# A graph layer in split products: the fourth chunk of Z split too, two small steps moved to ScalarE, and the last graph finished in halves

### Which function is being tuned?

```python
A1 = A2 = adj[g]
eye = I(512); shifted = roll(eye, 1, axis=0)
A = [A1, A2, shifted, A1.T, A2.T, shifted.T, eye]             # 7 relations
HW[r] = x[g] @ W[r, :128] + (W_edges[r] @ W[r, 128:])         # 128x128 weights
out = max_r(A[r] @ HW[r]) + b
y[g] = layernorm(x[g] + out)                                  # over 128 features
```

### What was edited?

All four chunks of Z are split; the chunk that was unsplit comes last, and its remainder is GpSimd's. ScalarE writes the rounded sums into `sum_parts` in one step; GpSimd only takes the remainders. ScalarE also forms variance plus epsilon and the negated mean. In the last graph Z and Y are kept by chunk, the Y relations, the last two maxima, the transposes, the residual and the statistics go in two halves of two chunks, and VectorE scales the second half without a shift. Loads of `adj` no longer wait for Z's products after graph 3.

```diff
-WHOLE_Z, SPLIT_Z = (0,), (1, 2, 3)
+SPLIT_Z = (1, 2, 3, 0)
-LAST_ON_VECTOR, LAST_ON_SCALAR = (0, 1), (2, 3)
+LAST_ON_SCALAR, LAST_ON_VECTOR = (0, 1), (2, 3)
...
+        def by_node(g, tile):
+            if g == GRAPHS - 1:
+                return tile[:].rearrange("p (k h e) -> p h k e", k=C, e=2)
+            return tile[:]
...
+        def half_bank(n, h):
+            return ((rel_ps[2], z_ps), (rel_ps[3], xt_ps))[n][h][:, half(0)]
+
+        def half_back(h):
+            return (back_ps, rel_ps[0])[h][:, half(0)].rearrange("p (j f) -> p j f", j=2)
...
 # SyncE, load_a and load_x
-                after(sp, z_mm, g - 2)
                 if g == 3:
+                    sp.wait_ge(z_mm, 1)
...
 # ScalarE
+            def round_sums(g):
+                n = 2 * C
+                for s in a_hi_done:
+                    act.wait_ge(s, g + 1)
+                act.wait_ge(at_hi_done if g else at0_done, C * max(g, 1))
+                act.wait_ge(pads_done, 5)
+                after(act, sums_tr, g - 1)
+                after(act, parts_done, g - 1)
+                parts = sum_parts[g % 2][:].bitcast(F32R).rearrange("p (b a n) -> p b a n", a=2, n=n)
+                act.activation(parts[:, :, 0, :], sums[g % 2][:].rearrange("p (a n) -> p a n", a=1).to_broadcast([P, 8, n]),
+                               ACT.Copy).then_inc(sums_hi_done, 1)
+
+            def constants(g):
+                act.wait_ge(mean_done, C * (g + 1))
+                after(act, rstd_done, g)
+                act.activation(var_eps[:], mean_var[:, :, 1], ACT.Identity, bias=eps[:, 0:1]).then_inc(var_done, 1)
+                after(act, shift_done, g)
+                act.activation(neg_mean[:], mean_var[:, :, 0], ACT.Copy, scale=-1.0).then_inc(neg_mean_done, 1)
...
                 split_z(g)
+                round_sums(g)
                 if more:
                     split_xt(g + 1)
...
                 start_max(g)
+                constants(g - 1)
                 spread_sums(g, (2, 3))
...
 # VectorE
+            def take_max_half(n, h):
...
+                dve.tensor_tensor((best_by_chunk if n else best)[:, half(h)], half_bank(n, h), best[:, half(h)], ALU.max
+                                  ).then_inc(max_done, 1)
+
+            def finish_half(h):
...
+                dve.tensor_tensor(t[:, chunks, :], half_back(h),
+                                  xb[g % 2][:, chunks, :], ALU.add).then_inc(t_done, 1)
...
+                    dve.bn_stats(stats[:, j, :], t[:, j, :]).then_inc(stats_done, 1)
...
+                    dve.bn_aggr(mean_var[:, j, :], stats[:, j, :]).then_inc(mean_done, 1)
+                dve.wait_ge(mean_done, C * g + 2 * h + 2)
+                dve.tensor_tensor(var_eps[:, chunks], mean_var[:, chunks, 1], eps[:, chunks], ALU.add).then_inc(var_done, 1)
...
-            add_residual(GRAPHS - 1)
-            statistics(GRAPHS - 1)
-            mean_and_variance(GRAPHS - 1)
+            for h in range(2):
+                take_max_half(0, h)
+                take_max_half(1, h)
+            for h in range(2):
+                finish_half(h)
...
-                dve.tensor_scalar(o[1][:, j, :], t[:, j, :], rstd[:, j:j + 1], shift[:, j:j + 1],
-                                  ALU.mult, ALU.add).then_inc(o_last_done, 1)
+                dve.tensor_scalar(o[1][:, j, :], t[:, j, :], mean_var[:, j, 0:1], rstd[:, j:j + 1],
+                                  ALU.subtract, ALU.mult).then_inc(o_last_done, 1)
...
 # GpSimd
-                pool.tensor_tensor(sums_hi[:], sums[g % 2][:], zeros[:], ALU.add).then_inc(sums_hi_done, 1)
                 pool.wait_ge(sums_hi_done, g + 1)
...
-                pool.tensor_copy(parts[:, :, 0, :],
-                                 sums_hi[:].bitcast(F32).rearrange("p (a n) -> p a n", a=1).to_broadcast([P, 8, n])
-                                 ).then_inc(parts_done, 1)
...
-                pool.tensor_tensor(var_eps[:], mean_var[:, :, 1], eps[:], ALU.add).then_inc(var_done, 1)
-                after(pool, shift_done, g)
-                pool.tensor_tensor(neg_mean[:], zeros[:, 0:C], mean_var[:, :, 0], ALU.subtract
-                                   ).then_inc(neg_mean_done, 1)
...
+                split_at(g, SPLIT_Y_GPSIMD[0])
                 split_sums(g)
-                for k in SPLIT_Y_GPSIMD:
-                    split_at(g, k)
+                split_at(g, SPLIT_Y_GPSIMD[1])
...
                     split_x(g + 1)
+                    split_a(g + 1, 2)
                 scale_and_shift(g - 1)
                 if g + 1 < GRAPHS:
-                    split_a(g + 1, 2)
                     split_a(g + 1, 3)
                     add_bias(g + 1)
+                    split_a(g + 1, 0)
...
+            pool.tensor_tensor(rstd[:, 0:2], var_eps[:, 0:2], neg_half[:, 0:2], ALU.pow).then_inc(rstd_done, 1)
...
+            pool.tensor_tensor(shift[:, 0:2], neg_mean[:, 0:2], rstd[:, 0:2], ALU.mult).then_inc(shift_done, 1)
+            pool.wait_ge(var_done, g + 2)
+            pool.tensor_tensor(rstd[:, 2:4], var_eps[:, 2:4], neg_half[:, 2:4], ALU.pow).then_inc(rstd_done, 1)
...
 # TensorE
-                for j in WHOLE_Z:
-                    op = pe.matmul(z_ps[:], xs[g % 3][:, j, :], a[g % 3][:, j, :], start=False, stop=j == WHOLE_Z[-1])
...
+                    for h in range(2):
+                        for n, r in enumerate(Y_RELS):
+                            product(half_bank(n, h), (w_hi[:, r, :], w_lo[:, r, :]),
+                                    (yt_hi[:, half(h)], yt_lo[:, half(h)]), False, True).then_inc(rel_mm, 1)
...
-            transpose_back(GRAPHS - 1)
+            for h in range(2):
+                transpose_half_back(h)
```

More of the change, by code:

```diff
@@ L110, in graph_layer @@
         o = ring("o", 2, [P, C, OUT])
-        sums_hi = sb("sums_hi", [P, 2 * C], F32R)
         sum_rows = sb("sum_rows", [P, NODES], F32R)
@@ L213, in in_chunks, with products_of, half @@
         def in_chunks(g, tile):
-            if g == 0:
+            if g in (0, GRAPHS - 1):
                 return tile.rearrange("p (k h e) -> p k h e", k=C, e=2)
             return tile.rearrange("p (h k e) -> p k h e", k=C, e=2)
+        def by_node(g, tile):
+            if g == GRAPHS - 1:
+                return tile[:].rearrange("p (k h e) -> p h k e", k=C, e=2)
+            return tile[:]
+        def products_of(g, tile):
+            if g == GRAPHS - 1:
+                return tile[:].rearrange("p (h k e) -> p h k e", k=C, e=2)
+            return tile[:]
+        def half(h):
+            return slice(h * NODES // 2, (h + 1) * NODES // 2)
+        def half_bank(n, h):
+            return ((rel_ps[2], z_ps), (rel_ps[3], xt_ps))[n][h][:, half(0)]
+        def half_back(h):
+            return (back_ps, rel_ps[0])[h][:, half(0)].rearrange("p (j f) -> p j f", j=2)
         def chunks_of(tile):
@@ L245, in load_x @@
                 after(sp, xb_done, g - 2)
-                after(sp, z_mm, g - 2)
+                if g == 3:
+                    sp.wait_ge(z_mm, 1)
                 if g in (3, 4):
@@ L300, in split_a @@
                     after(act, z_mm, g - 1)
-                    after(act, parts_done, 2 * (g - 1))
+                    after(act, parts_done, g - 1)
                 act.activation(a_hi[g % 2][:, j, :], a[g % 3][:, j, :], ACT.Copy,
@@ L331, in split_z @@
                 after(act, rel_mm, NR * g - len(Y_RELS))
-                act.activation(zt_hi[:], z_ps[:], ACT.Copy).then_inc(zt_hi_done, 1)
+                act.activation(by_node(g, zt_hi), products_of(g, z_ps), ACT.Copy).then_inc(zt_hi_done, 1)
             def split_y(g):
@@ L336, in split_y @@
                 after(act, rel_mm, NR * g)
-                act.activation(yt_hi[:], y_ps[:], ACT.Copy).then_inc(yt_hi_done, 1)
+                act.activation(by_node(g, yt_hi), products_of(g, y_ps), ACT.Copy).then_inc(yt_hi_done, 1)
             def spread_sums(g, chunks):
@@ L373, in _ @@
             split_xt(0)
+            round_sums(0)
             split_z(0)
@@ L445, in split_z @@
                 dve.wait_ge(zt_hi_done, g + 1)
-                dve.tensor_tensor(zt_lo[:], z_ps[:], zt_hi[:].bitcast(F32), ALU.subtract).then_inc(zt_lo_done, 1)
+                dve.tensor_tensor(by_node(g, zt_lo), products_of(g, z_ps), by_node(g, zt_hi).bitcast(F32),
+                                  ALU.subtract).then_inc(zt_lo_done, 1)
             def split_y(g):
                 dve.wait_ge(yt_hi_done, g + 1)
-                dve.tensor_tensor(yt_lo[:], y_ps[:], yt_hi[:].bitcast(F32), ALU.subtract).then_inc(yt_lo_done, 1)
+                dve.tensor_tensor(by_node(g, yt_lo), products_of(g, y_ps), by_node(g, yt_hi).bitcast(F32),
+                                  ALU.subtract).then_inc(yt_lo_done, 1)
             def take_max(g, q):
@@ L490, in mean_and_variance @@
                     dve.bn_aggr(mean_var[:, j, :], stats[:, j, :]).then_inc(mean_done, 1)
+            def take_max_half(n, h):
+                g = GRAPHS - 1
+                done = NR - len(Y_RELS) + len(Y_RELS) * h + n
```

(100 more changed lines are left out.)

### What does the profiler show before the change?

One profiled execution on the slowest core, in us unless ns is written; L12 is line 12 of the kernel. 1 busy time (PEld: TensorE's weight loads), 2 busy tenths in 40 slices (PEclk: granted clock), 3 DMA queues, 4 the chain that ended last, 5 costly groups with the idle time before them and its releaser, 6 DMA issues.

```text
span 219.9 us, 3892 instructions
## 1 busy us (share of the span) xinstructions
PE 205.4 (93%) x937; PEld 151.2 (69%) x937; DVE 186.9 (85%) x396; ACT 171.1 (78%) x463; POOL 175.2 (80%) x226
## 2 busy tenths in 40 slices
PE   6698989999999999999999999999999999999940
PEld 2285746777877777777777777777778777777720
DVE  3133779999999999999999999999999999999771
ACT  2485678878989888989889888989899898886601
POOL 3006959999898989898998989898998989896602
PEclk9999999999999999999999999999999999999995
DMA  5999999999799999999799999999899944101011
GB/s 181 283 210 271 319 293 266 257 284 216 214 172 240 217 205 218 190 259 235 229 173 212 222 191 236 199 254 199 230 183 233 225 102 95 51 0 48 1 48 48
DMA packets 59989, 42.37 MB, mean 193 GB/s; under 512 B 2688, under 2 KB 51712, under 8 KB 59968
## 3 DMA queue, kind: packets, MB, share of 16 engines
q1 hardware_dynamic: 42880, 32.71, 65.4%
q10 hardware_dynamic: 16960, 9.18, 22.3%
q0 software_dynamic: 128, 0.26, 0.5%
HBM read 37.94 MB, written 4.19 MB: 192 GB/s over the span
## 4 chain that ended last, share of the span: by engine, by line
PE 80%; DVE 8%; ACT 4%; DMA 3%; issue 2%; SPq 1%; POOL 1%; ACTq 0%; DVEq 0%; POOLq 0%
PE rel_ps L671 11%; PE rel_ps L673 10%; PE rel_ps L672 10%; PE y_ps L671 6%; PE y_ps L673 6%; PE y_ps L672 6%; PE z_ps L685 5%; PE z_ps L672 4%; PE z_ps L673 4%; PE z_ps L671 4%; DMA a<-in_adj_dram 3%; PE back_ps L661 3%; PE rel_ps L728 3%; DVE best L463 3%; PE xt_ps L654 3%
## 5 line engine op out<-in xcount | busy, mean ns | idle before, releaser
L561 POOL TENSOR_TENSOR a_lo<-a,a_hi 128x512 fp32r<-128x512 f32 x45 | 57.6, 1296 | 1.8 <-ACT a_hi L302 1.8
L310 ACT ACTIVATE at_hi<-at 128x512 fp32r<-128x512 f32 x60 | 37.3, 624 | 12.0 <-DVE at L430 12.0
L302 ACT ACTIVATE a_hi<-a 128x512 fp32r<-128x512 f32 x64 | 40.0, 626 | 4.7 <-DMA a<-in_adj_dram 3.9
L430 DVE STREAM_TRANSPOSE at<-blocks 128x512 f32<-128x512 f32 x60 | 39.3, 693 | 0.0
L567 POOL TENSOR_TENSOR at_lo<-at,at_hi 128x512 fp32r<-128x512 f32 x30 | 38.3, 1298 | 0.0
L463 DVE TENSOR_TENSOR best<-rel_ps,best 128x512 f32<-128x512 f32 x48 | 32.9, 686 | 3.3
L361 ACT ACTIVATE o<-t,shift,rstd 128x128 f32<-128x128 f32 x62 | 25.5, 483 | 6.8 <-POOL shift L613 6.8
L460 DVE SCALAR_TENSOR_TENSOR best<-rel_ps,c_col,best 128x512 f32<-128x512 f32 x32 | 24.0, 750 | 5.8 <-PE rel_ps L673 3.7
L671 PE MATMUL y_ps<-at_hi,x_hi 128*128 128x512 f32 x58 | 23.9, 412 | 0.3 <-DVE at_lo L436 0.3
L346 ACT ACTIVATE sum_rows<-z_ps,masks 128x128 fp32r<-128x128 f32 x64 | 20.6, 387 | 2.9 <-PE z_ps L667 2.0
L673 PE MATMUL y_ps<-at_hi,x_lo 128*128 128x512 f32 x58 | 22.7, 392 | 0.0
(11 more groups left out here) (88 smaller groups left out, 503.0 us busy)
## 6 DMA issues: line engine op xcount, KB each, us to landing
a<-in_adj_dram SPq DMA_DIRECT2D x29, 512.0 KB, 7.2
blocks<-in_adj_dram SPq DMA_DIRECT2D x30, 256.0 KB, 8.8
blocks<-in_adj_dram ACTq DMA_DIRECT2D x30, 256.0 KB, 9.9
xs<-in_x_dram SPq DMA_DIRECT2D x31, 128.0 KB, 9.0
out_dram<-o SPq DMA_DIRECT2D x30, 128.0 KB, 3.8
a<-in_adj_dram ACTq DMA_DIRECT2D x2, 256.0 KB, 5.6
a<-in_adj_dram SPq DMA_DIRECT2D x2, 256.0 KB, 5.7
a<-in_adj_dram ACTq DMA_DIRECT2D x1, 512.0 KB, 9.6
```

Source lines behind the costliest of these rows:

```text
L302: act.activation(a_hi[g % 2][:, j, :], a[g % 3][:, j, :], ACT.Copy, accum_out=sums[g % 2][:, j:j + 1]).then_inc(a_hi_done[j], 1)
L310: act.activation(at_hi[g % 2][:, k, :], at[g % 2][:, k, :], ACT.Copy, accum_out=sums[g % 2][:, C + k:C + k + 1]).then_inc(at_hi_done, 1)
L430: dve.transpose(at[g % 2][:, k, :], blocks[g % 3][:].rearrange("p i (h k e) -> p k i h e", k=C, e=2)[:, k]).then_inc(at_tr, 1)
L561: pool.tensor_tensor(a_lo[g % 2][:, SPLIT_Z.index(j), :], a[g % 3][:, j, :], a_hi[g % 2][:, j, :].bitcast(F32), ALU.subtract).then_inc(a_l ...
```

### How long did it take before?

| what | value |
|---|---|
| median of 3 runs (range) | 223.59 us (223.0 to 224.91) |
| the profiled execution, its span | 221.69 us, 219.9 us |
| busy: PE, DVE, ACT, POOL | 93%, 85%, 78%, 80% |
| share of PE in the chain that ended last | 80% |
| a_lo splits on POOL | x45, mean 1296 ns |
| sums_hi on POOL, idle before it | x16, mean 410 ns; 13.9 us, released by ACT |
| yt_hi on ACT, idle before it | x16, mean 599 ns; 14.9 us, released by PE |
| DVE idle before its maxima L463 and L460 | 3.3 us, 5.8 us |
| granted TensorE clock, mean | 0.986 |
| last graph: best_by_chunk, back_ps, t, first stats, first mean_var begin at | 210.80, 211.55, 212.25, 212.97, 213.88 us |

### What was expected?

TensorE was taken to set the pace, about 12.19 us a graph, with VectorE close behind. From 223.6 us, less 1.2 in the loop and 1.4 at the end, came about 221.0 us, range 218.8 to 223.0.

### What happened to the run time?

Slower: a run takes 4.8% more time than it did.

The changed kernel takes 236.07 us in the median (233.37 to 239.99) against 223.58 us before; the ratio is 1.0485, with an interval of 1.041 to 1.056. It is slower by almost 5%, where a gain of about 1% had been forecast. Ratios and intervals leave out runs that lie over 1.5% above the fastest of their kernel (here 237.17 and 239.99 us), and so can differ from the quotient of the medians.

A forecast was written before the change was run, and what follows sets the result against it.

The forecast's parts named there:

- 1.2 us saved in the loop over the graphs: Loop over 15 graphs: about half of TensorE's 2.4 us gain is left after VectorE waits a little in each graph.
- 1.4 us at the end: Last graph: with work in halves and no shift, scaling starts near 214.7, 1.4 us earlier.
- the fourth chunk of Z saves 0.16 us a graph: TensorE, each graph: a split chunk takes 0.69 us instead of 0.85; 2.4 us over 15 graphs if TensorE stays the limit.
- GpSimd should keep up: GpSimd, each graph: one more 1.3 us split, some 1.1 us given away; its 13.9 us waiting for the sums leaves room.
- ScalarE's three steps: ScalarE, each graph: 0.25, 0.2 and 0.2 us, absorbed by waiting, but the first exceeds 0.14 us of room before VectorE's next maximum.
- The strongest way to the slower side: ScalarE's steps, 0.65 us a graph, delay first maximum and Y split 0.3 us; the VectorE-ScalarE loop limits, about 224.3 us.
- The end in halves: Last graph: last maximum, transposes and residual wait for two chunks only; last scaling 1.4 us earlier, from 6.0 us after Y.
- The last half's statistics: Last graph, second half: statistics put at 213.6, with the last Y product at 210.07.
- Its power: Last graph, second half: the power takes 1.0 us, after that of the first half, before scaling near 214.7.
- The start: Start of the program: should hardly change.

### Why was the prediction wrong?

About 221.0 us had been forecast, with 1.2 us saved in the loop over the graphs and 1.4 us at the end; the changed kernel took 236.07 us.

The main cause of the loss: the change moves one of GpSimd's remainders of the transposed chunks ahead of its sums, so that it runs at the same time as VectorE's two remainders. Both engines then read two SBUF tensors, and they hold each other up: VectorE's two take 2.54 us, where they took 1.64 before and take 1.25 with nothing in their way. VectorE, already busy for 11.72 us of a period, then sets the pace, TensorE waits for its remainders before the second chunk of Y, and the period goes from 12.19 to 13.01 us. This is shown from both sides. With nothing but this order moved in the kernel before, it took 234.0 us against 223.1 for the kernel before beside it, with a period of 13.01 us. With the changed kernel left as it is, but VectorE's second operand taken from PSUM (which gives a wrong remainder and keeps order and waits), the period was 12.03 us and the time 222.5 us.

- That the fourth chunk of Z saves 0.16 us a graph on TensorE was right: it takes 0.68 us instead of 0.85, and without the collision the period falls to 12.03 us. That this makes the whole launch faster is not shown: 222.5 us against 223.1 is within the scatter.
- That GpSimd should keep up, because it had waited 13.9 us in all for the sums, is the step that failed. Its amount of work did fit. But its waiting, 0.72 us in the graph read, and the small step behind it covered all but the first 0.49 us of the stretch in which VectorE makes its remainders (103.39 to 105.03 in the trace of before). The prediction took this time for room to spare and asked only whether GpSimd would finish; it did not ask what VectorE does meanwhile, and it put no price on moving a remainder ahead of the sums. In place of nothing, it cost 0.82 us a graph. The trace of before held the hint: the same instruction had a median of 682 ns and a maximum of 1691.
- That ScalarE's three steps would make VectorE wait at the first maximum and cost half of the gain was wrong as well: with the three steps in place and the collision gone, the period was 12.03 us and nothing of the gain was missing. There the first maximum started 2.83 us after the split of Z, not later than before (3.08), and VectorE went from its own preceding remainder into the next maximum without a wait. The room between the end of the first maximum and the start of the next, 0.14 us before, was 0.23 us there (113.46 to 113.69).
- The strongest way to the slower side was named as a loop through ScalarE, for 224.3 us. The slower side came another way, and with 0.82 us a graph it was far larger than the 0.14 us (0.3 less 0.16) of that loop.
- The end in halves was right in kind and mis-sized: 1.4 us earlier was forecast for the last scaling. It came 0.6 to 0.7 us earlier after the last Y product, and the end of the span 1.0 us. The last half's statistics were put 3.5 us after the last Y product and end at 4.3 us (228.63), because VectorE does the first half's first: the second half's transposes end at 226.42, and its residual starts at 227.30. Two chunks also take more than half the time of four (statistics 0.49 against 0.87 us). Its power took 0.70 us, less than the 1.0 us put in. In the changed kernel even this gain was lost again, as the collision in the last graph held the last Y product back by some 0.9 us; without the collision the stretch from the last split of Z to the end was 17.3 us, against 18.2 us before.
- The start came 2.7 us later in the profiled execution, with the first chunks of `adj` landing later (the first rounding begins at 8.27 instead of 6.12 us). The same loads are issued in the same order. With the order alone changed, whose start is that of the kernel before, the first split of Z came at 16.5 us instead of 14.4. Part of it is thus scatter between executions; whether the change adds to it stays open.

The loss has two layers. With the fourth chunk unsplit again and the new order kept, it took 234.3 us: the order suffices. With the old order and the fourth split kept, it took 230.3 us and 12.62 us a graph: GpSimd's splits of `a` then reach 0.95 us into VectorE's remainders, and GpSimd, with 11.6 us of work, also waits 0.62 us for the sums that ScalarE now rounds. The old order alone therefore does not rescue the change; which of the two, the fourth split or that wait, keeps the last 0.43 us a graph stays open.

The Trainium skill, page "SBUF — State Buffer", section "SBUF: two separate sides", says that VectorE and GpSimd share a pair of SBUF ports by an exclusive lock, held for a whole instruction, and that a VectorE instruction with two SBUF inputs needs it against a GpSimd instruction that reads SBUF. The traces agree: VectorE's second remainder began at 110.81 under GpSimd's, which ended at 112.03, and ended 0.55 us after that, about as long as one takes alone (0.66 us); and with one input in PSUM nothing was held up.

### What carries over to other kernels?

Idle time of GpSimd is not free when VectorE has instructions with two SBUF inputs: before work is moved into it, look at which instruction of VectorE stands in the same stretch, and whether one of its inputs lies in PSUM. An instruction whose longest time is over twice its median in the trace of before can be a warning that such a collision exists; here the order of the work had kept it to about 0.4 us a graph (two instructions of 0.86 us in the mean, 0.66 undisturbed). When two engines are each busy for more than 90% of the period (here VectorE 11.72 and GpSimd 11.25 of 12.19 us), a move on one is costed against the other's timeline, and not by its own total.

### What did the runs show that was not expected?

- GpSimd is held up too: its remainder took 1.63 and 1.68 us in the two collisions read and 1.28 without, and its small step on the sums 0.70 us behind VectorE's second remainder instead of 0.25.
- VectorE's other work goes on unhindered beside GpSimd: the transposes from SBUF to SBUF had a mean of 688 ns, the maxima with one input in PSUM 688, as before (694 and 687).
- ScalarE's steps on four or 64 values a partition took 0.19 to 0.30 us each; the three together, 0.73 us a graph, were hidden once the collision was gone (period 12.03 us). They are not hidden in every order: with the old order and the fourth split, GpSimd waited 0.62 us for one of them.
